# Register loads to the head of VectorE's program, one GpSimd scaling into the first attention band, the fourth reciprocal earlier

## What was changed

VectorE's two register loads, with a wait for the four small inputs (`small_in`), go to the head of its program, ahead of the first bn_stats. GpSimd makes the sixth scaled copy (index 5) after the fourth frame (g = 3) of the first attention band, where before it made it at the end of the front; copies 6 and 7 follow after g = 5 and g = 7, where they followed after g = 4 and g = 6. VectorE takes the fourth reciprocal (index 3) after the first of the four scores of g = 0, where it took it after all four and an addition of bias to keys.

```diff
             def front_pool(pool):
...
-                scaled(pool, 5)
                 pool.wait_ge(wide_ready, 2)
...
             def front_vector(dve):
                 nonlocal band_of_dve, share_of_dve
 
+                dve.wait_ge(small_in, SMALL_IN)
+                band_of_dve = dve.value_load(own_band[0:1, 0:1], min_val=0, max_val=NBLK - OWN)
+                share_of_dve = dve.value_load(own_band[0:1, 1:2], min_val=0, max_val=SHARES - 1)
+
                 def moments(part):
                     dve.wait_ge(x_in[part], 16)
...
                 nc.vector.tensor_copy(bias3[64:65, :, :], bres[0:1, 1]).then_inc(split_done, 1)
                 dve.wait_ge(split_done, 4)
-                band_of_dve = dve.value_load(own_band[0:1, 0:1], min_val=0, max_val=NBLK - OWN)
-                share_of_dve = dve.value_load(own_band[0:1, 1:2], min_val=0, max_val=SHARES - 1)
                 dve.wait_ge(table_steps, TABLE_IN)
...
-            SCALED_LATE = {4: 6, 6: 7}
+            SCALED_LATE = {3: 5, 5: 6, 7: 7}
...
                 for g in range(PAIRS):
                     m, s = pair(g)
-                    recip(g + LEAD["recip"])
+                    if g != 1:
+                        recip(g + LEAD["recip"])
                     if g % HEADS == 0:
                         for h in range(HEADS):
                             score(g + HEADS + h)
+                            if g == 0 and h == 0:
+                                recip(3)
                             if g == 0 and h == 1:
                                 add_k(dve, QP, NBLK - 1)
```

## The computation

```python
def reference(x, ...):                      # x: 2 x 128 x 64 x 64, float32
    # layer 0: group norm, then neighbourhood attention (4 heads, 7x7) and an MLP
    x = x + conv_attn(_gn(x), ...)          # LN, qkv, softmax(q.k + rpb) v, proj, LN, w1, +r, LN, w2, relu, LN, w3, +r
    # layer 1: causal linear attention and a top-2 mixture of 8 experts on the tokens
    t = _to_tokens(x)
    t = t + linear_attn(_ln_t(t), W, b)
    t = t + ffn(_ln_t(t), router_w, router_b, expert_w, expert_b)
    return _from_tokens(t, x)

def _gn(v, G=32, eps=1e-5):
    m = mean(v of each of 32 groups of channels)
    s = var(v of each group)
    return (v - m) / sqrt(s + eps)
```

## Where the time went without the edit

| | us |
|---|---|
| median of 3 runs | 245.49 (244.42 to 256.34) |
| the profiled execution's own time | 243.91 |
| its span, slowest core (core 2) | 241.9 |
| spans of the 8 cores | 237.9 to 241.9 |
| busy: PE / DVE / ACT / POOL | 212.8 / 187.6 / 163.8 / 148.5 |
| granted TensorE clock, mean of the cores | 0.984 to 0.995 |

### Profiler output for the unedited kernel

One profiled execution on the slowest core, in us unless ns is written; L12 is line 12 of the kernel. 1 busy time (PEld: TensorE's weight loads), 2 busy tenths in 40 slices (PEclk: granted clock), 3 DMA queues, 4 the chain that ended last, 5 costly groups with the idle time before them and its releaser, 6 DMA issues. The chain is left out here.

```text
span 241.9 us, 9048 instructions; the slowest of 8 cores (237.9 to 241.9 us)
## 1 busy us (share of the span) xinstructions
PE 212.8 (88%) x3181; PEld 164.1 (68%) x3181; DVE 187.6 (78%) x1003; ACT 163.8 (68%) x496; POOL 148.5 (61%) x213
## 2 busy tenths in 40 slices
PE   0169999979799999999999979799999979999965
PEld 0167976747568786868777858586788858865434
DVE  0467979778468989898989868588998975889951
ACT  2027577568687989788979994599898673327351
POOL 5324559725985989798979986273644444017561
PEclk9999999999999999999999999999999999999995
DMA  6999396362243223340000000000000000000001
GB/s 74 290 329 288 54 237 179 105 166 86 80 130 89 84 83 85 89 136 5 4 7 3 4 4 3 0 3 1 3 1 1 0 3 0 0 4 0 22 22 45
DMA packets 18962, 16.44 MB, mean 68 GB/s; under 512 B 2965, under 2 KB 17254, under 8 KB 18918
## 3 DMA queue, kind: packets, MB, share of 16 engines
q1 hardware_dynamic: 18784, 15.86, 24.5%
q10 hardware_dynamic: 134, 0.02, 0.0%
HBM read 11.66 MB, written 4.20 MB: 66 GB/s over the span
## 5 line engine op out<-in xcount | busy, mean ns | idle before, releaser
L1102 ACT ACTIVATE E<-S,smin 128x140 f32<-128x140 f32 x128 | 51.1, 404 | 4.1 <-DVE smin L1031 4.1
L974 POOL TENSOR_TENSOR FR<-E,erec 128x280 f32<-128x280 f32 x64 | 41.3, 656 | 17.6 <-DVE erec L1040 16.5
L172 POOL TENSOR_TENSOR rs<-ve,halfneg 128x4 f32<-128x4 f32 x32 | 32.9, 1027 | 26.6 <-DVE ve L164 25.9
L1169 PE MATMUL VP<-keep,FR 128*112 128x128 f32 (+2 forms) x256 | 37.7, 277 | 1.5 <-POOL FR L974 1.2
L1014 ACT ACTIVATE PT<-VP 112x512 f32<-112x512 f32 x48 | 28.4, 593 | 13.7 <-PE VP L1169 13.4
L1169 PEld LDWEIGHTS VP<-keep,FR 128*112 128x112 f32 (+2 forms) x256 | 27.6, 127 | 12.9 <-issue 7.5
L1102 ACT ACTIVATION_READ_ACCUMULATOR E<-S,smin 128x1 f32 x128 | 24.8, 194 | 0.0
L1031 DVE CUSTOM_DVE_ANT_0 S<-TR,tab 128x140 f32<-128x140 f32 x96 | 22.7, 298 | 0.0
L1152 PE MATMUL TR<-KEY,Q 32*32 32x140 f32 x768 | 19.6, 290 | 1.8 <-issue 1.8
L1184 PE MATMUL TB<-PT,V 112*32 112x64 f32 x1024 | 17.9, 221 | 1.0 <-issue 1.0
L1152 PE MATMUL PREP<-KEY,Q 32*32 32x140 f32 x256 | 18.0, 289 | 0.2 <-DVE yn L760 0.2
(11 more groups left out here) (349 smaller groups left out, 590.2 us busy)
## 6 DMA issues: line engine op xcount, KB each, us to landing
V<-values SPq DMA_DIRECT2D x72, 56.0 KB
att<-in_x SPq DMA_DIRECT2D x4, 512.0 KB, 9.0
xT<-in_xt SPq DMA_DIRECT2D x4, 512.0 KB, 15.3
values<-vtok SPq DMA_DIRECT2D x9, 224.0 KB, 2.7
tab<-bias_table SPq DMA_DIRECT2D x8, 210.0 KB
bias_table<-far SPq DMA_DIRECT2D x3, 210.0 KB
EW<-in_expw SPq DMA_DIRECT2D x1, 512.0 KB
out<-oT SPq DMA_DIRECT2D x4, 128.0 KB, 1.9
```

The source lines that it names most:

```text
L172: inc(nc.gpsimd.tensor_tensor(rs[k][:, m, :], ve[k][:, m % 2, :], halfneg[:], ALU.pow), f"rs{k}")
L974: nc.gpsimd.tensor_tensor(frames[:, g % DEEP], E[:, g % DEEP], erec[:, g % DEEP, :].unsqueeze(2).broadcast_to([P, 2, NK]), ALU.mult).then_ ...
L1102: nc.scalar.activation(E[:, g % DEEP, t, :], S[:, g % DEEP, t, :], ACT.Exp, bias=smin[:, g % DEEP, t:t + 1], scale=-1.0, accum_out=esum[:, ...
L1169: ins = nc.tensor.transpose(PP[g % 2][0:keys_in, at:at + P], FR[:, g % DEEP, begin:begin + keys_in], ident)
```

## Measured

The kernel now needs 0.51% more time.

| | before | with the change |
|---|---|---|
| median, 20 runs each | 244.37 us | 245.01 us |
| ratio of the times | | 1.0051, interval 1.0027 to 1.0076 |
| spans of the 8 cores, profiled execution | 237.9 to 241.9 us | 238.8 to 244.1 us |
| slowest core in the profile | core 2 | core 5 |

The change makes the kernel 0.5% slower, about 1.2 us. Some executions, with one or more cores at a lower granted clock, take longer; the medians here are over all executions, and the ratios and the averages over cores further down are over the others alone. In the one profile of each kernel, the average core is 0.5 us behind at its first score, 0.8 us at 67 us and 1.0 us at the end (240.7 against 239.7 us).

The account below looks back on a forecast made before the run. VectorE was taken as what all wait for at the front's end, GpSimd as saturated in the band. Terms +1.8 to +3, -1.6 and -0.5 to -1 us sum to about zero: 245.2 us, range 243.0 to 247.3.

Parts of the forecast that it names:

- The delay at the head: Head of VectorE's program: loads wait for the small inputs, so statistics end 1.8 us later, on some cores nearly 3.
- The loads gone from ahead of the first score: End of the front: taking VectorE's register loads out of 1.69 us of idle time gives about 1.6 us.
- The scaling had cost nothing at the end of the front: End of the front: GpSimd's 1.27 us scaling was free, since GpSimd then waited 4.28 us for the first reciprocal.
- The gain of 0.5 to 1 us in the band: First band: GpSimd's saturated stretch ends about 0.6 us earlier, TensorE waits 1.65 us on it; 0.5 to 1 us may return.
- GpSimd's hole of 2.84 us: First band: GpSimd's wait for the fourth reciprocal, said to fit a 0.6 us multiplication and the moved 1.27 us scaling.
- The way I had named as the strongest to a slower end: Head and band: delay is 3 us on cores that end last, band gives nothing; +1.4 us, 246.9 us.

## Review

### Why the prediction was wrong

The main cause of the slowdown is the place of the register loads at the head of VectorE's program. The loads and the wait for the small inputs ahead of them start the image's statistics later, and everything in the front follows the statistics. With everything else of the change kept and the wait and the two loads put into an idle stretch behind the moments, the span averaged over the cores was 237.24 us; the kernel before had 238.69 on that chip, and the change had 0.95 us more than before on another. So the place costs 2.4 us (standard error near 0.25), and the rest of the change earns 1.45. By the slowest core, the time against the kernel before was 0.9959 (0.9911 to 1.0007) with the loads in the idle stretch and 1.0051 (1.0027 to 1.0076) with the change.

- **The delay at the head, forecast as 1.8 to nearly 3 us and carried in full: right.** The aggregation of the moments started 2.7 us later in the first profile of the change (16.13 us against 13.42, mean of the cores) and 2.4 later in the second. For core 2 the forecast was 1.8 us; it was 0.6 in the first profile and 3.1 in the second, as the small inputs came at 8.45 and at 10.65 us there. In the span averaged over the cores it splits into 1.66 us for the two loads and 0.74 for the wait, measured with the wait alone at the head. From the aggregation to GpSimd's eighth and last power of the front took 28.48 us before and 28.14 and 28.02 in the two profiles of the change; kernels without the loads at the head lay between 28.10 and 28.46, so a few tenths that the front gave back can't be told from their spread.
- **The loads gone from ahead of the first score, forecast as 1.6 us: right for that part alone.** With only the loads moved, the stretch between VectorE's last cast of the front and its first score operation fell from 1.70 to 0.04 us. In the whole change it fell only to 0.77, as the cast had itself moved up by 0.9 us and TensorE's scores came last.
- **"The scaling had cost nothing at the end of the front": wrong.** The argument looked at the queue behind it, in which GpSimd waited 4.28 us for a reciprocal, and not at its neighbour. A VectorE copy of 384 bf16 numbers in one partition took 1.15 us beside GpSimd's scaling and 0.25 us without it. That is 0.9 us on VectorE's path, on every core. It stood in no term of the sum.
- **These two gains don't add.** From the eighth power of the front to the third store of queries, moving the loads alone brought 1.7 us, the scaling alone 1.0, and both together 1.6 to 1.8. It shows at the first score operation already: it came 5.65 us after the eighth power before, 4.75 with the scaling alone moved, 4.00 with the loads alone and 3.83 to 3.90 with both. TensorE's scores leave no room for more. On core 2, with the loads alone moved, the last of them ended at 45.89 us and VectorE's cast at 46.06; with all of the change the cast ended at 46.29, but the last score only at 46.86, 0.2 us ahead of VectorE's first operation on it. Behind that, TensorE's own row of turns and projections sets the pace as soon as VectorE's keys come early enough. On core 2 TensorE stood idle for 1.44 us until VectorE's keys before the change, and for none with the loads moved alone or with all of it:

Before, TensorE's timeline on core 2:

```profile
51.76 1.25 PE L330 MATMUL KP<-Y,WQ 128*128 128x512 f32 x2 [1.44 <-DVE KEY L361]
```

With the change, the same core:

```profile
46.49 0.37 PE L1156 MATMUL TR<-KEY,Q 32*32 32x140 f32 x3
...
50.04 1.25 PE L330 MATMUL KP<-Y,WQ 128*128 128x512 f32 x2
```

With the loads moved alone:

```profile
45.36 0.53 PE L1154 MATMUL TR<-KEY,Q 32*32 32x140 f32 x4
...
49.08 1.25 PE L330 MATMUL KP<-Y,WQ 128*128 128x512 f32 x2
```

Counted from VectorE's last normalization ahead of it (44.49, 44.26 and 43.14), that projection began after 7.27, 5.78 and 5.94 us.

- **The gain of 0.5 to 1 us in the band: wrong, and this is the step that failed the sum.** The forecast put the fourth frame and the scaling into GpSimd's hole of 2.84 us and had GpSimd's unbroken work behind it end about 0.6 us earlier, and TensorE waiting less for it (one wait of 1.65 us). They did go into the hole. But GpSimd then waited 0.59 and 0.96 us for the next two reciprocals, and had one scaling more to do in the band: its tenth frame began 16.59 us after the first score and not 15.65 (mean of the cores), 0.9 us later. Nor was GpSimd the limit there. With its tenth frame anywhere from 15.65 to 16.89 us after the first score, VectorE took 18.83 us from the first score to its third store of queries before, and 18.7 to 19.1 in the six kernels with all or a part of the change. On core 2 VectorE's longest wait for scores in that stretch was 2.93 us before and 2.71 after. With this term at zero the forecast's own numbers give +0.2 to +1.4 us, and +0.8 to +1.1 with the head as the profiles have it (2.4 and 2.7 us). The measured slowdown is 1.2 us.

The time forecast, 245.2 us, is near the 245.01 measured, but only since the kernel before turned out at 244.37 over 20 runs and not at the 245.49 of the first three. As a difference the forecast was about zero, and the measured one is +0.5%. So the nearness is luck of the baseline. The way I had named as the strongest to a slower end, the full delay at the head and nothing back from the band, is what happened.

### What to carry to other kernels

A short operation at the head of an engine's program is not free because the engine is idle there: if it waits for an input that comes after the first data, it turns work that ran under the transfers into work that stands behind them. Look for an idle stretch that another engine ends; the same two loads cost 1.66 us at the head and nothing in a gap of 1.86 us. Before two gains at one place are added, ask what the second engine in line would allow: here the loads taken from ahead of the first score brought 1.7 us, the scaling moved away 1.0, and together they brought no more than the larger one. And a hole that is filled can open again one step later: ask what the next operation behind it waits for.

### What the runs showed that I had not expected

A VectorE copy of one partition lasted 1.15 us until GpSimd's scaling of 1.26 us ended, and 0.25 us alone; the cast from f32 to bf16 behind it, which ran beside no scaling in either kernel, took 0.35 us both times. In the totals by line such an operation can't be noticed: it is short and runs once.

The two register loads took 1.5 to 2.1 us at the head, from the moment at which GpSimd saw the small inputs to the first statistics, where they took 1.69 ahead of the first score. Their own records were 0.55 and 0.32 us in the quiet places and up to 0.75 and 0.90 at the head, where GpSimd loads a register from the same tile at the same time. Whether that is what stretched them wasn't tried; GpSimd's own load there took from 0.50 to 1.28 us even in the kernel before, with no load of VectorE beside it.
